# Attention in a four-layer convolution kernel: the query parts of a row are prepared and transferred one tile earlier

## The edit

The rounding of the two query parts moves from tiles 1 and 3 of a row to tiles 0 and 2, the subtraction from tiles 2 and 4 to 1 and 3. In the loop of the queue, the transfer to DRAM and the loads back come one turn earlier, at turns 1 and 2 of a row. The late tap of tile 3 moves to tile 4.

```diff
-        TAP_TILES = (0, 3, 5)
+        TAP_TILES = (0, 4, 5)
...
                 values_in(n)
                 if n == 1:
                     queries_in(1)
-                tr, tc = divmod(n - VBUFS + 2, TC)
+                tr, tc = divmod(n - 1, TC)
                 if 1 <= tr < TR - 1 and tc == 0:
                     queries_out(tr + 1)
                 if 1 <= tr < TR - 1 and tc == 1:
                     queries_in(tr + 1)
...
-                if tc in (2, 4) and tr < TR - 2:
-                    query_rest(tr + 2, (tc - 2) // 2)
+                if tc in (1, 3) and tr < TR - 2:
+                    query_rest(tr + 2, tc // 2)
...
-                if tc in (1, 3) and tr < TR - 2:
-                    query_round(tr + 2, (tc - 1) // 2)
+                if tc in (0, 2) and tr < TR - 2:
+                    query_round(tr + 2, tc // 2)
```

## The computation

```python
qkv = conv3x3_depthwise(gn(x), qkv_w) + qkv_b          # 3 x 128 channels
q, k, v = heads(qkv)                                   # 8 heads of 16
k_win, v_win = k[:, R, Cc], v[:, R, Cc]                # 8 x 8 keys, dilation 2, clamped at the edges
logits = einsum('bijnd,bipjqnd->bijnpq', q * scale, k_win)
attn = softmax(logits over the 64 keys)
out = einsum('bijnpq,bipjqnd->bijnd', attn, v_win)
x = x + proj_w @ out + proj_b
# then: a recurrent 9-tap row convolution down and up, a 3x3 convolution, a deformable 3x3 convolution
```

## The kernel as it stood

| what | value |
|---|---|
| median of three runs | 1313.87 us (1309.11 to 1314.81) |
| profiled execution | 1309.59 us |
| its span, slowest core (of 8: 1292.4 to 1307.5) | 1307.5 us |
| TensorE busy | 1144.1 us, 88% |
| VectorE busy | 822.2 us, 63% |
| GpSimd busy | 458.4 us, 35% |
| ScalarE busy | 432.8 us, 33% |
| granted TensorE clock, mean per core | 0.939 to 0.95 |
| query parts back from DRAM (`pad<-qparts`), 72 transfers | 6.4 us to landing, median |
| query parts to DRAM (`qparts<-work`), 12 transfers | 4.3 us to landing, median |

### One profiled run, no edit

One profiled execution on the slowest core, in us unless ns is written; L12 is line 12 of the kernel. 1 busy time (PEld: TensorE's weight loads), 2 busy tenths in 40 slices (PEclk: granted clock), 3 DMA queues, 4 the chain that ended last, 5 costly groups with the idle time before them and its releaser, 6 DMA issues.

```text
span 1307.5 us, 36488 instructions; the slowest of 8 cores (1292.4 to 1307.5 us)
## 1 busy us (share of the span) xinstructions
PE 1144.1 (88%) x16072; PEld 982.4 (75%) x16072; DVE 822.2 (63%) x1355; ACT 432.8 (33%) x837; POOL 458.4 (35%) x420
## 2 busy tenths in 40 slices
PE   0977999999997999999999997599676999999997
PEld 0643888888886888888888885355376999999996
DVE  6825888986992111112333335955558999999996
ACT  1443676765764000001100001000024555555542
POOL 0335474211100600001000001945236777777751
PEclk9985998986997999999999998799897999999998
DMA  9368678887644000000000000000000000000000
GB/s 250 75 163 186 124 146 155 159 145 131 144 83 179 3 3 3 3 3 3 3 3 2 3 3 2 1 1 0 1 1 1 2 1 2 7 1 1 8 1 7
DMA packets 64246, 65.42 MB, mean 50 GB/s; under 512 B 16513, under 2 KB 59985, under 8 KB 63577
## 3 DMA queue, kind: packets, MB, share of 16 engines
q1 hardware_dynamic: 53417, 56.01, 19.3%
q0 software_dynamic: 3536, 4.06, 2.2%
q10 hardware_dynamic: 7136, 3.02, 1.0%
HBM read 56.43 MB, written 10.69 MB: 51 GB/s over the span
## 4 chain that ended last, share of the span: by engine, by line
PE 70%; DVE 9%; DMA 8%; issue 5%; POOL 4%; SPq 2%; DVEq 1%; ACT 1%; POOLq 0%; ACTq 0%
PE ps L1246 25%; PE ps L1364 14%; PE ps L1282 6%; PE ps L1349 6%; PE ps L1184 4%; DVE pad L1573 4%; DMA pad<-values 3%; PE ps L1171 3%; POOL work L666 2%; PE ps L1112 2%; PE ps L1159 2%; DMA qparts<-work 2%; PE ps L1315 2%; PE ps L1213 1%; DMA XG<-in_x 1%
## 5 line engine op out<-in xcount | busy, mean ns | idle before, releaser
L1246 PE MATMUL ps<-pad,w1T 128*64 128x96 f32 x6840 | 327.0, 249 | 34.0 <-DVE pad L1573 33.9
L1246 PEld LDWEIGHTS ps<-pad,w1T 128*64 128x64 f32 x6840 | 291.3, 137 | 68.8 <-DVE pad L1573 67.0
L1364 PE MATMUL ps<-Fwin,pad 128*128 128x176 f32 x1296 | 220.1, 316 | 10.7 <-issue 5.7
L1573 DVE SCALAR_TENSOR_TENSOR pad<-ps,pad 128x96 f32<-128x96 f32 x190 | 48.9, 258 | 285.1 <-PE ps L1246 285.1
L1364 PEld LDWEIGHTS ps<-Fwin,pad 128*128 128x128 f32 x1296 | 196.2, 192 | 12.6 <-issue 7.1
L750 POOL TENSOR_TENSOR pad<-pad 128x768 f32<-128x768 f32 x108 | 160.7, 1489 | 83.9 <-PE ps L1349 64.7
L666 POOL TENSOR_TENSOR work<-pad 128x392 f32<-128x392 f32 (+1 forms) x52 | 72.5, 1423 | 195.3 <-DVE pad L1449 195.3
L1015 ACT ACTIVATE pad<-ps 128x384 f32<-128x384 f32 x216 | 94.3, 488 | 92.8 <-PE ps L1349 92.5
L1349 PE MATMUL ps<-cst,pad 128*128 128x128 f32 x693 | 98.0, 277 | 11.9 <-POOL pad L750 7.4
L782 ACT ACTIVATE tiny<-tiny 128x1 f32<-128x1 f32 x4 | 0.8, 202 | 321.2 <-DVE tiny L1440 321.2
L1514 DVE TENSOR_REDUCE pad<-ps 128x8 f32<-128x968 f32 x72 | 83.6, 1162 | 36.7 <-PE ps L1159 36.3
(11 more groups left out here) (219 smaller groups left out, 1613.4 us busy)
## 6 DMA issues: line engine op xcount, KB each, us to landing
pad<-qparts SPq DMA_DIRECT2D x72, 192.0 KB, 6.4
pad<-values SPq DMA_DIRECT2D x144, 64.3 KB
qparts<-work SPq DMA_DIRECT2D x12, 576.0 KB, 4.3
XG<-in_x SPq DMA_DIRECT2D x4, 1152.0 KB, 12.5
XG<-in_x SPq DMA_DIRECT2D x12, 384.0 KB, 9.4
work<-in_L_conv_feat_s SPq DMA_DIRECT2D x1, 4096.0 KB
work<-kparts SPq DMA_DIRECT2D x36, 96.0 KB, 4.3
pad<-in_qmask POOLq DMA_DIRECT2D x12, 264.0 KB, 5.4
```

The costliest lines, as they stand in the source:

```text
L1246: m = mm(ps[o, bank, 0:W], w1T[:, t, o], rows[:, src, t:t + W], start=False, stop=(t == 8))
L1364: i = mm(ps[:, 3 * (c % 2) + j // 2, 256 * (j % 2):256 * (j % 2) + WINS * CPG], PTS[(2 * c + j // 3) % 4][0:WK, 128 * (j % 3):128 * (j % 3 ...
L1573: V.scalar_tensor_tensor(out=rw, in0=ps[:, bank, 0:W].unsqueeze(1), scalar=0.0, in1=rw, op0=ALU.max, op1=ALU.add).then_inc(S["row_new"], 1)
```

## Expected

TensorE runs attention tiles almost without pause, interrupted once per row by the transfer queue's chain (about 2 us a row), which keeps its length. Only query-part waits shrink: 1313.9 - 1.5 = 1312.4 us, range 1303 to 1320 us.

## Timing with the edit

Change in run time: +1.1%.

The changed kernel took 1328.04 us, median of four runs, against 1311.91 us for the kernel before beside it; the ratio is 1.0107 with a 95% interval of 1.0058 to 1.0155. 1328 us lies outside the predicted range.

What follows compares the result with a forecast made beforehand.

Steps and rivals of the forecast that it cites:

- the same 4.50 us, the same issues and the same 9.95 us between: Transfer queue, once per row: query parts out 4.50 us, late values 9.95 us; the loop costing 2 us keeps its length.
- the values stay six tiles behind the weighing that frees their buffer: Values buffers: late values become tile 21's, freed by weighing tile 15, still six tiles apart.
- has room; the late taps are off the path: ScalarE and GpSimd: both have room, and three late taps following one another are off the path; no time counted.
- The slack for the scores: Query parts' landing before the scores: gains a tile (3.3 us) of slack; half of 2.9 us waits counted, 1.5 us.
- The strongest rival that I named: Attention tiles: stall falls elsewhere, adding a lower-clock stretch, 10 us, giving 1323 us; slower by over 0.5%: chance 0.13.

## Afterwards

### Why the prediction was wrong

The forecast was next to no change, 1312.4 us; the measured time was 1328.04 us against 1311.91, 1.1% slower.

**The main cause.** The late values are the loads that stand last in the transfer block that SyncE's queue carries once per row (query parts out, six loads back, X, late values), and TensorE waits for them before it weighs the values of that tile (L1184). The block moved one tile earlier, but the load of the masks, which GpSimd issues on a queue of its own, did not: it came 3.8 us later with respect to the block, about the length of a tile. In the rows in which GpSimd still computes late taps, it issues the masks behind the second subtraction and the taps that follow, 3.6 us each: the subtraction moved up with the block, but one tap stood behind it before the change and two after. In the blocks of rows 2 to 5 the masks were therefore under way from 5.1 to 12.5 us after the weighing that opens the block, not from 1.3 to 8.1, in the midst of the query loads, and the late values landed at 21.4 us, not 20.6; six tiles of TensorE at 3.28 us, less the 1.04 us of the weighing itself, ask for them at 18.6 us. With that load alone put ahead of the late taps, and the rest of the change as it was, the values of these rows landed at 19.9 us, rows 1 to 5 of the attention fell from 117.0 to 110.3 us (111.2 before the change), and the kernel took 1312.86 us against 1310.14 (ratio 1.0020, interval 0.9985 to 1.0056, where the changed kernel has 1.0107). That is the number that shows it. Moving the masks is enough to take the loss back; since the values landed even earlier than before the change, it does not measure exactly how much of the loss the masks made. The Trainium skill, "DMA: Bandwidth & Descriptors", section "Queues, rings and completion order", says that each DMA engine takes turns between the queues that have work for it, packet by packet. This case agrees as far as the two queues go: with a load on GpSimd's queue moved, the late values of SyncE's queue landed 1.5 us earlier. No run here shows the turns by packet.

**The step that failed: "the same 4.50 us, the same issues and the same 9.95 us between".** The reasoning that the values stay six tiles behind the weighing that frees their buffer was right, and so was the order of the queue. The step says that the block and its transfers keep their length when they move by a tile. But I took the transfers' times over as constants of the kernel, and looked only at one queue. The time from the first issue to the landing of the late values went from 10.0 to 10.7 us in rows 2 to 5 (and from 9.2 to 9.4 us in the later rows). The values already landed 1.4 us later than the 18.6 us that TensorE allows (20.0 us, a mean over all rows), so there was no slack to take up what was added. From the weighing that opens the block to that of the late values, six tiles, TensorE took 22.2 us before and 23.0 us after (mean of ten rows and eight cores); ten times 0.8 us is most of the 8.9 us that the attention lost.

**GpSimd "has room; the late taps are off the path".** Half right. Moving rounding, subtraction and taps without the transfers gave a ratio of 1.0021 (0.9996 to 1.0046): no engine waited for the taps in a way that cost much. What I missed is that GpSimd's program order also carries the issue of a transfer, and that the taps ahead of it set when it meets the others.

**The slack for the scores.** The forecast gained 1.5 us, half of what TensorE waited for query parts. Its direction was right: these waits of the scores fell from 3.4 us per core to none. But the pauses ahead of the weighings rose from 2.9 to 8.4 us, so the two together went from 6.3 to 8.4 us. With the transfers alone moved and the subtraction left behind, the kernel took 1325.66 us against 1313.02, with 13.5 us of weighing pauses: the place of the block costs, not the place of the arithmetic.

**The clock.** The strongest rival that I named, one more stretch at the lower level for 10 us, was what the pauses turned into. The time at 1.2 GHz rose from 28.7 to 38.9 us per core, which at half speed is 5.1 us, beside 4.5 us more of pauses; the attention lost 8.9 us. The slowest core sets the metric, and it had 79 us at the lower level (the granted clock over 130 to 385 us was 0.87, where the same core had 0.96 before), so that the loss on the slowest core is larger than the mean. About half of what this core lost lies in rows 6 to 10 (126.6 us; the same core had 109.7 us before), whose masks came as early as before; the other seven cores took 110.7 us there as a mean, where all eight took 110.1 before. Why the low clock met this core there is not shown. I gave this the smallest chance because I saw no reason for more pauses. The Trainium skill, "TensorE: Matmul & The Clock Gate", section "What's actually happening", has a monitor that sets the clock by how busy the array has been recently; the traces agree in that kernels with more pauses had more low clock (27.3, 28.7 and 31.2 us with pauses of 9 to 12 us, 35.0 us twice with 13 to 15, 38.9 and 44.4 us with 16 to 20).

**The late values as the common link.** With X reloaded behind them, the values of rows 2 to 5 of the changed kernel landed at 20.1 us, the weighing pauses fell to 3.3 us, and it took 1313.45 us against 1310.14 (ratio 1.0027, interval 0.9993 to 1.0061), though its masks stayed in the midst of the query loads (5.6 to 13.3 us). Two unlike steps, one on each queue, that both make these values land earlier both took most of the loss back.

**What stays open.** Neither brings the changed kernel clearly below the one before, though the waits for query parts are gone. With the masks sooner, rows 6 to 10 took 115.1 us against 110.1 before, and the pauses of TensorE within a group of matmuls, where all operands are there, were 8.0 us per core against 5.2. With the transfers early they stand in tiles 20, 26, 52 and 56 among others, which have next to none with the transfers late. The traces tie them to the fetch of instructions: each of the 271 such pauses over 0.15 us in the attention of seven profiled kernels (before, changed and five variants, eight cores each) ends 1.2 to 2.1 us after a block of 16384 bytes has landed on the instruction queue. There are 25 of them over the eight cores before and 51 after, while the blocks themselves take 1.1 us (median) in both. Why more of them come too late with the transfers early is open; no run isolated it.

### What to carry to other kernels

When a block of transfers is moved, list what every queue has in flight at the new place, those of an engine whose program order is arithmetic above all: a load that stands behind two operations on GpSimd moves with them, not with the block it shares the DMA engines with. A transfer's time taken from a row holds for the company that it had there. Where a loop of buffers is already as long as the compute that covers it, tenths of a microsecond per turn come out as pauses and then again through the clock; put the loads that nothing waits for soon (masks, the reload of X) ahead of the block or behind it.

### What the runs showed of the hardware that was not expected

- The issue of one mask load (264 KB) kept GpSimd from its next operation for 4.2 to 6.4 us (median 4.6, rows 2 to 4 of all cores) where it went out ahead of the late taps and the block, and for 5.3 to 9.2 us (median 7.1) in the changed kernel, in the midst of the query loads; the profile calls it "issue" and counts only 0.68 us as busy.
- Pauses of TensorE within a group of matmuls, whose operands were all there, last up to 4.6 us on one core and sum to 5.2 us per core before and 7.6 after. One of 3.61 us on core 0 of the changed kernel starts at 227.75 us; the instruction queue moves a block of 16384 bytes from 228.3 to 229.9 us, and TensorE goes on at 231.4 us. The Trainium skill, "Runtime: NRT & Kernel Launch", section "Instruction fetch mechanics", has instructions refilled in blocks of 16 KiB by a DMA queue of the sequencer, at a cost that it calls mostly hidden; the size agrees with the trace, the cost was not hidden here.
